# A recommendation tower on one core: the last table lookup in two steps, grams interleaved with the layers, extra matmuls in two waits

### Which function is being tuned?

```python
e = jnp.stack([tbl_0[ids[:, 0]], tbl_1[ids[:, 1]], ...], axis=1)
combined = jnp.concatenate([dense[:, None, :], e], axis=1)          # 512 x 27 x 128
interactions = jnp.einsum('bfd,bgd->bfg', combined, combined)
z = jnp.concatenate([dense, interactions[:, iu, ju]], axis=1)       # iu, ju: above the diagonal
h = jnp.concatenate([z, dense], axis=1)
h = jnp.maximum(h @ W_top1 + b_top1, 0.0)                           # 607 -> 512
h = jnp.maximum(h @ W_top2 + b_top2, 0.0)                           # 512 -> 256
y = h @ W_top3                                                      # 256 -> 1
```

### What was edited?

The ninth lookup is done in two steps, for tile 0's 128 samples and then for the other 384, in a PSUM bank each of the layers' tile; two of the second step's 24 matmuls stand ahead of gram 0 and 22 are spread over its 32 steps, and ScalarE copies the two parts apart. The grams go step by step, with single matmuls of the layers between the steps: the pair products of tile t - 1 from step 13 on in grams 1 and 2, the dense part of tile 1 in gram 2, and that of the last tile in gram 3. ScalarE takes both halves of the ReLUs of tiles 0 to 2, VectorE copies fewer groups ahead of the first gram's transposition. Six float32 matmuls of the identity by itself, whose result nobody reads, stand behind the last gram, and two behind the last pair transposes.

```diff
+KEEP = 6
+KEEP_MORE = 2
+        found_first_ps = layer_ps[:, 2, 0:P]
+        found_others_ps = layer_ps[:, 3, 0:(TILES - 1) * P]
...
+            def look_up_first_tile(j):
+                for part in range(PARTS):
+                    wait_for_part(j, part)
+                    for c in range(VC):
+                        if part == 0:
+                            pe.wait_ge(onehot_ready, VC * j + c + 1)
+                        last = pe.matmul(found_first_ps, part_of(j, part, c), onehot[:, j % HOTS, c, 0:P],
+                                         start=(part == 0 and c == 0), stop=(part == PARTS - 1 and c == VC - 1))
+                last.then_inc(found, 1)
+
+            def look_up_other_tiles(j, steps):
+                for i in steps:
+                    part, c = i // VC, i % VC
+                    last = pe.matmul(found_others_ps, part_of(j, part, c), onehot[:, j % HOTS, c, P:TILES * P],
+                                     start=(i == 0), stop=(i == PARTS * VC - 1))
+                    if i == PARTS * VC - 1:
+                        last.then_inc(found, 1)
+
+            def gram_step(t, q):
+                for k in range(QUADS):
+                    one = cols[:, t, Q * k + q, :]
+                    last = pe.matmul(gram_rows[Q * k:Q * (k + 1), q, 0:G], one, one[:, 0:G], start=True, stop=True)
+                if q == Q - 1:
                     last.then_inc(gram_done, 1)
...
+            def beside_gram(i, q, count, first):
+                span = Q - first
+                return range(i + count * max(q - first, 0) // span, i + count * max(q + 1 - first, 0) // span)
...
+            def keep_warm(count):
+                for _ in range(count):
+                    pe.matmul(turned[:, 1, 0, :], identity[:], identity[:], start=True, stop=True)
...
-            pe.wait_ge(cols_zeroed, 1)
+            steps = PARTS * VC
+            look_up_first_tile(RESIDENT - 1)
+            transposes(1, 3)
+            look_up_other_tiles(RESIDENT - 1, range(2))
             pe.wait_ge(found_copied, RESIDENT)
-            first, second = range(0, C1 // 2), range(C1 // 2, C1)
-            gram_part(0, range(0, 8))
-            transposes(1, 3)
-            gram_part(0, range(8, 16))
+            wait_for_tile(0)
+            for q in range(Q):
+                gram_step(0, q)
+                look_up_other_tiles(RESIDENT - 1, beside_gram(2, q, steps - 2, 0))
             transposes(1, 4)
-            gram_part(0, range(16, 24))
             transposes(2, 0)
-            gram_part(0, range(24, Q))
-            layer1_dense(0)
-            transposes(2, 1)
-            gram_part(1, range(0, 16))
-            turn_pairs(0)
-            gram_part(1, range(16, 24))
-            transposes(2, 2)
-            layer1_pairs(0, first)
-            gram_part(1, range(24, Q))
-            layer1_pairs(0, second)
+            layer1_dense(0, range(C1))
+            pe.wait_ge(found_copied, RESIDENT + 1)
+            wait_for_tile(1)
+            for q in range(Q):
+                gram_step(1, q)
+                if q == 2:
+                    transposes(2, 1)
+                if q == 7:
+                    turn_pairs(0)
+                if q == 9:
+                    transposes(2, 2)
+                layer1_pairs(0, beside_gram(0, q, C1 * CHUNKS, 13))
...
-            layer1_dense(3)
             transposes(3, 3)
             transposes(3, 4)
-            gram_part(LAST, range(Q))
+            wait_for_tile(LAST)
+            for q in range(Q):
+                gram_step(LAST, q)
+                if q >= 12 and q % 4 == 0 and q < 28:
+                    layer1_dense(LAST, range((q - 12) // 4, (q - 8) // 4))
+            keep_warm(KEEP)
             turn_pairs(LAST)
-            layer1_pairs(LAST, range(C1))
+            keep_warm(KEEP_MORE)
+            layer1_pairs(LAST, range(C1 * CHUNKS))
...
-            relu_h1(0)
+            relu_h1(0, both)
             copy_groups([(2, 3), (2, 4)])
-            relu_h2(0)
+            relu_h2(0, both)
...
-            copy_groups([(1, 3), (1, 4), (2, 0)])
+            copy_groups([(1, 3)])
             turn_gram(0)
             halve_gram(0)
-            copy_groups([(2, 1), (2, 2)])
+            copy_groups([(1, 4), (2, 0), (2, 1), (2, 2)])
             turn_gram(1)
-            relu_h1(0)
             copy_groups([(2, 3), (2, 4)])
             halve_gram(1)
-            relu_h2(0)
```

More of the change, by code:

```diff
@@ L47 @@
 BANKS = 2
+PARTS = 3
 WARM = 13
+KEEP = 6
+KEEP_MORE = 2
 BANK = 512
@@ L239, in transposes, with part_of, wait_for_part @@
                 last.then_inc(group_turned[b], 1)
+            def part_of(j, part, c):
+                b = j % TABLES
+                upper = slice(2 * c * D + 1, 2 * (c + 1) * D, 2)
+                return (table_halves[:, b, upper], rest_halves[:, b, upper], low[:, b, c * D:(c + 1) * D])[part]
+            def wait_for_part(j, part):
+                if part == 0:
+                    pe.wait_ge(table_landed[j], 32)
+                elif part == 1:
+                    pe.wait_ge(rest_ready, j + 1)
+                else:
+                    pe.wait_ge(low_ready, j + 1)
             def look_up(j):
@@ L245, in look_up @@
                     pe.wait_ge(found_copied, j - 1)
[L246 to L258, removed]
-                last.then_inc(found, 1)
[L261 to L272, removed]
+                for part in range(PARTS):
+                    wait_for_part(j, part)
+                    for c in range(VC):
+                        if part == 0:
+                            pe.wait_ge(onehot_ready, VC * j + c + 1)
+                        last = pe.matmul(found_ps[j % 2], part_of(j, part, c), onehot[:, j % HOTS, c, :],
+                                         start=(part == 0 and c == 0), stop=(part == PARTS - 1 and c == VC - 1))
@@ new lines, in look_up_other_tiles, with wait_for_tile @@
+            def look_up_other_tiles(j, steps):
[5 more added lines that the diff above has]
+                        last.then_inc(found, 1)
+            def wait_for_tile(t):
+                if t > 0:
+                    pe.wait_ge(gram_turned, t)
+                for b in range(BANKS):
+                    pe.wait_ge(group_copied[b], uses(t, NG, b))
@@ L288, in layer1, with layer1_dense, layer1_pairs @@
                                  start=start and n % 2 == 0, stop=stop, skip_group_check=True)
-            def layer1_dense(t):
+            def layer1_dense(t, ns):
                 pe.wait_ge(w1d_summed, 1)
[L294 to L297, removed]
+                for n in ns:
+                    if t > 0 and n % 2 == 0:
+                        pe.wait_ge(h1_relued[n // 2], t)
                     layer1(n, w1ds, dense_t[:, t, :], start=True)
[L300 to L306, removed]
+            def layer1_pairs(t, steps):
+                for i in steps:
+                    n, c = i // CHUNKS, i % CHUNKS
+                    if i == 0:
+                        pe.wait_ge(w1p_landed, 16)
+                        pe.wait_ge(pairs_copied, t + 1)
+                    last = layer1(n, w1p[:, c, :], pairs[:, t % 2, c, :], stop=(c == CHUNKS - 1))
+                    if n % 2 == 1 and c == CHUNKS - 1:
                         last.then_inc(h1_done[n // 2], 1)
+            def beside_gram(i, q, count, first):
+                span = Q - first
+                return range(i + count * max(q - first, 0) // span, i + count * max(q + 1 - first, 0) // span)
             def layer2(t, ns):
@@ L328, in layer3 @@
                 last.then_inc(y_done, 1)
+            def keep_warm(count):
+                for _ in range(count):
+                    pe.matmul(turned[:, 1, 0, :], identity[:], identity[:], start=True, stop=True)
             pe.wait_ge(identity_ready, 1)
-            for _ in range(WARM):
-                pe.matmul(turned[:, 1, 0, :], identity[:], identity[:], start=True, stop=True)
+            keep_warm(WARM)
             for j in range(RESIDENT):
@@ L337, in _ @@
                     transposes(t, k)
-                look_up(j)
-            pe.wait_ge(cols_zeroed, 1)
+                if j < RESIDENT - 1:
+                    look_up(j)
+            steps = PARTS * VC
+            look_up_first_tile(RESIDENT - 1)
+            transposes(1, 3)
+            look_up_other_tiles(RESIDENT - 1, range(2))
             pe.wait_ge(found_copied, RESIDENT)
-            first, second = range(0, C1 // 2), range(C1 // 2, C1)
-            gram_part(0, range(0, 8))
-            transposes(1, 3)
-            gram_part(0, range(8, 16))
+            wait_for_tile(0)
+            for q in range(Q):
+                gram_step(0, q)
+                look_up_other_tiles(RESIDENT - 1, beside_gram(2, q, steps - 2, 0))
             transposes(1, 4)
-            gram_part(0, range(16, 24))
             transposes(2, 0)
-            gram_part(0, range(24, Q))
-            layer1_dense(0)
-            transposes(2, 1)
-            gram_part(1, range(0, 16))
-            turn_pairs(0)
```

(78 more changed lines are left out.)

### Where does the old version spend its time?

One profiled execution on the slowest core, in us unless ns is written; L12 is line 12 of the kernel. 1 busy time (PEld: TensorE's weight loads), 2 busy tenths in 40 slices (PEclk: granted clock), 3 DMA queues, 4 the chain that ended last, 5 costly groups with the idle time before them and its releaser, 6 DMA issues.

```text
span 120.0 us, 3513 instructions
## 1 busy us (share of the span) xinstructions
PE 104.5 (87%) x1558; PEld 72.2 (60%) x1558; DVE 66.8 (56%) x126; ACT 34.4 (29%) x51; POOL 66.0 (55%) x75
## 2 busy tenths in 40 slices
PE   4968999999999999999698759999999996416993
PEld 4933545454545545454287649988987975415990
DVE  4089999999999999950034604911354223070022
ACT  4111566270707172433310312401241241001200
POOL 2777776777767777677777677776740000000000
PEclk9999999999999999999999999999999999995589
DMA  1799999999797999212122222221220000000000
GB/s 53 244 260 297 260 260 261 257 261 230 193 238 199 274 250 252 75 44 59 51 49 71 49 57 57 49 66 49 62 53 0 5 0 0 5 0 5 3 0 1
DMA packets 5736, 13.80 MB, mean 115 GB/s; under 512 B 1845, under 2 KB 1845, under 8 KB 5721
## 3 DMA queue, kind: packets, MB, share of 16 engines
q1 hardware_dynamic: 3544, 9.11, 28.8%
q0 software_dynamic: 2176, 4.46, 15.1%
HBM read 13.57 MB, written 0.00 MB: 113 GB/s over the span
## 4 chain that ended last, share of the span: by engine, by line
PE 75%; DVE 12%; issue 6%; DMA 4%; ACT 1%; SPq 0%; DVEq 0%
PE gram L253 13%; PE gram L257 13%; PE layer_ps L287 12%; PE gram L249 12%; PE gram L271 11%; PE layer_ps L318 6%; PE turned L238 5%; DVE grams L500 5%; DMA ids_wide<-small_ids 4%; DVE onehot L515 2%; PE layer_ps L281 2%; PE layer_ps L327 2%; DVE cols L402 2%; DVE rest L525 1%; DVE h L486 1%
## 5 line engine op out<-in xcount | busy, mean ns | idle before, releaser
L219 POOL DMA_INDIRECT rows<-table,ids_sb x68 | 65.2, 959 | 21.8 <-issue 20.4
L515 DVE TENSOR_SCALAR onehot<-ids,row_number 125x512 bf16<-125x512 f16 x72 | 23.3, 392 | 4.1 <-ACT ids L438 4.1
L271 PE MATMUL gram<-cols 128*32 128x28 f32 x1024 | 13.4, 196 | 6.8 <-issue 4.8
L249 PE MATMUL gram<-onehot,table 125*128 125x512 bf16 x72 | 17.0, 379 | 1.0 <-DMA table<-table 1.0
L402 ACT COPY cols<-turned 128x512 f32<-128x512 f32 (+1 forms) x14 | 13.1, 950 | 15.0 <-PE turned L238 15.0
L253 PE MATMUL gram<-onehot,rest 125*128 125x512 bf16 x72 | 17.0, 379 | 0.3 <-DVE rest L525 0.3
L257 PE MATMUL gram<-onehot,low 125*128 125x512 bf16 x72 | 17.0, 379 | 0.0
L271 PEld LDWEIGHTS gram<-cols 128*32 128x32 f32 x1024 | 11.2, 109 | 9.7 <-issue 7.9
L443 ACT COPY cols<-gram 128x512 f32<-128x512 f32 x9 | 9.6, 1064 | 24.2 <-PE gram L257 24.2
L287 PE MATMUL layer_ps<-pairs,w1p 126*128 126x128 f32 x96 | 14.6, 316 | 0.9 <-ACT pairs L432 0.9
L402 DVE COPY cols<-turned 128x512 f32<-128x512 f32 (+1 forms) x6 | 5.6, 939 | 16.9 <-PE turned L238 16.9
(11 more groups left out here) (33 smaller groups left out, 55.2 us busy)
## 6 DMA issues: line engine op xcount, KB each, us to landing
table<-table SPq DMA_DIRECT2D x9, 448.0 KB
ids_wide<-small_ids SPq DMA_DIRECT2D x9, 256.0 KB, 7.0
rows<-table,ids_sb POOLq DMA_INDIRECT x68, 6.1
w1p<-w_pairs SPq DMA_DIRECT2D x1, 756.0 KB
w1d<-w_dense SPq DMA_DIRECT2D x1, 512.0 KB, 7.1
w2s<-w SPq DMA_DIRECT2D x1, 512.0 KB, 11.5
table<-table SPq DMA_DIRECT2D x9, 52.0 KB
dense_sb<-dense SPq DMA_DIRECT2D x1, 256.0 KB, 7.7
```

Source lines behind the costliest of these rows:

```text
L219: pool.indirect_dma_start(rows[:, t, n, :], None, tables[n], bass.IndirectOffsetOnAxis(ap=ids_sb[:, t, f - 1:f].bitcast(U32), axis=0)).the ...
L249: pe.matmul(found_ps[j % 2], table_halves[:, j % TABLES, 2 * c * D + 1:2 * (c + 1) * D:2], onehot[:, j % HOTS, c, :], start=(c == 0), stop ...
L271: last = pe.matmul(gram_rows[Q * k:Q * (k + 1), q, 0:G], one, one[:, 0:G], start=True, stop=True)
L515: dve.tensor_scalar(onehot[:, j % HOTS, c, :], ids16[0:VP, j % 2, :], row_number[:, c:c + 1], None, ALU.is_equal).then_inc(onehot_ready, 1)
```

### What were the times without the change?

| what | value |
|---|---|
| median of 3 runs (lowest, highest) | 122.92 us (122.47, 124.51) |
| profiled execution, its own time | 121.84 us |
| its span in the trace | 120.0 us |
| TensorE busy, matmuls (weight loads) | 104.5 us, 87% (72.2 us, 60%) |
| VectorE, ScalarE, GpSimd busy | 56%, 29%, 55% |
| chain that ended last, by engine | TensorE 75%, VectorE 12%, issue 6%, DMA 4%, ScalarE 1% |
| one part of one lookup in that chain, 8 matmuls of 512 columns | 1.73 us |
| the 68 gathers, median from issue to landing | 6.1 us |
| first record of each gram 0, 1, 2, 3 on TensorE | 59.72, 67.33, 79.49, 101.25 us |

### What was predicted before the run?

The prediction took TensorE to bound the kernel, busy 87% of the span; savings of 2 (join), 3 (grams) and 2.9 us (tail) were to turn 122.9 into 115.0 us, range 112.0 to 118.5.

### Did it help?

The kernel now needs 1.8% more time.

The changed kernel takes 125.03 us (124.68 to 125.10) beside 122.81 us (122.47 to 124.51) of the kernel before on the same chip: 1.0185 times as long, 95% interval 1.0151 to 1.0218. It is slower, and the forecast was 115.0 us.

The account below looks back on a forecast made before the run.

Parts of the forecast that it names:

- the last lookup costs roughly 1 us more for 24 more matmuls: Lookup joining gram 0: price of doing the last lookup in two steps, roughly 1 us by the lookup's rate.
- gram 1 starts about 2 us earlier: Join of lookup and grams: copy wait of 1.15 us and pauses inside gram 0 go, worth 2 us.
- Long layer matmuls between the gram's give instructions time: Grams 1 and 3: pauses of 1.18 and 1.93 us shrink or go; with smaller waits at the seams, 3 us.
- Holding the clock in the tail: After the last gram: eight matmuls in two waits keep the clock from falling to half, worth 2.9 us.
- The strongest way to the other side: Whole kernel: clock falls anyway, pauses move, layer 2 waits, extra microsecond stays; about 123.5 us, no chance of its own.
- late ReLUs: Layer 2, in the contrary case: it waits for ScalarE's doubled ReLUs; no size of its own.
- the second step's extra microsecond: Last lookup, in the contrary case: the cost of 24 more matmuls, roughly 1 us, stays.

### Why was the prediction wrong?

The step that failed is the price of the interleaving. The prediction counted a matmul put between gram steps at its time in a stream, and put nothing for leaving a gram and coming back. A visit costs about 0.24 us beyond the work that it streams, 0.33 where the visitor is a float32 pair product.

The main cause: the change takes TensorE away from a gram about 60 times, for mostly one matmul each. A gram's matmuls hold 32 weight columns and the visitors 128, and each visit pays for two changes of width. With the same work in blocks, about ten visits, the kernel took 116.75 us and not 125.03, inside the range that the prediction gave. With the 22 visitors of gram 0 cut to 32 columns, in the same places and over the same 384 streamed columns, the gram fell from 10.77 to 6.60 us, and the kernel took 120.75 us; with 64 columns the gram took 11.10. So it is the change of width that costs: with 32 columns the gram's weights were loaded while the visitor streamed, with 128 only from 0.27 us after the visitor's start.

The price can be read from the changed kernel's trace. From one start to the next, 8 records of a gram between visitors take 0.20 us and 16 take 0.26, so 8 more cost 0.065 and a fixed 0.13 is left. A lookup matmul of 384 columns takes 0.163 us in a row of eight and 0.27 alone, which leaves 0.105. Together they are about 0.24 us a visit, which is also what gram 0 gained for each visit that went when its visitors were put in twos (2.63 us for 11), and what separates a visitor of 128 columns from one of 32. For gram 0 that gives 22 x 0.24 + 22 x 0.163 + 256 x 0.0081 = 10.9 us, beside 10.77.

This matches a rule of the Trainium skill, page TensorEngine Tiling (Array Packing), Tiling Modes, Key Properties: changing the tiling mode, not just the tile, drains the engine. The runs agree, since visitors of 64 and of 128 columns pay and visitors of the gram's own 32 do not, and they add the price: 0.24 us for going and coming back, 0.33 for a float32 pair product. Whether TensorE has to empty or only the weight loading is held up, the records do not separate.

Point by point:

- *Spread in the first gram, the last lookup costs roughly 1 us more for 24 more matmuls, and gram 1 starts about 2 us earlier.* This failed, because the visitors were priced at the rate of a stream. In a block such a price holds, and it is less than 1 us: the two steps stream as many columns as the one did, and took 1.34 + 0.42 + 3.68 = 5.44 us instead of 3 x 1.73 = 5.19, and gram 1 started at 65.24 instead of 67.33 us. Spread one by one, the same matmuls started gram 1 at 68.85.
- *Long layer matmuls between the gram's give instructions time, so the pauses go, for 3 us with the seams.* The pauses did go: TensorE's waits with no releaser at and inside the grams were 4.8 us before, the 1.15 us wait for a copy among them, and 0.2 after. But the visits that removed them cost more than they gave: the stages of grams 1 to 3 grew by 0.92 + 3.15 + 0.43 = 4.5 us. In blocks the pauses came back, 0.97 and 1.28 us the longest, and those three stages took 38.57 us, where they had taken 38.46. So the 3 us were to be had in neither form. With the visitors in twos gram 1 had no pause and took 8.69 us, in blocks 9.24; the kernel before needed 8.49 with its pause of 1.18 us.
- *Holding the clock in the tail is worth 2.9 us and costs nothing.* Right: from the last gram's transposition to the end 14.21 us became 11.39, and without the eight matmuls the kernel took 2.3 us more, 127.37 us.
- *The strongest way to the other side.* It named a falling clock, moved pauses, late ReLUs and the second step's extra microsecond, for 123.5 us. The first three did not happen, and the last measured 0.25 us in a block. A price of the interleaving itself was not considered, so that this figure came near the measured time is luck.

The kernel before had already shown a part of it. In the chain that ended last, four transposes between two lookups and four between two parts of gram 0 stand as:

```profile
52.95 0.44 PE turned L238 x4
...
60.67 0.59 PE turned L238 x4
```

The same work took 0.15 us longer as a visitor, and what the gram lost on its return comes on top.

### What carries over to other kernels?

Between matmuls of different weight widths count the switches, and price each way out and back as a fixed cost (0.24 to 0.33 us here) beside the streamed work; interleave in few, large pieces. A filler that is to cover another limit, as the pauses here, pays only if it covers more than its switches cost, and a visitor of the same width paid next to nothing. A wait of some 2.5 us on another engine can be filled with matmuls that nobody reads, if the trace shows the clock falling behind it.

### What did the runs show of the hardware?

- A visitor of the gram's own width costs little more than its stream: with 32 columns the 22 visitors and the gram took 6.60 - 0.74 = 5.86 us without the pause, beside 22 x 0.163 + 256 x 0.0081 = 5.66 us of streamed work. With 64 columns the same took 11.10 us, with 128 it took 10.77.
- Runs of tiny matmuls go at different paces. In the kernel with blocks 128 records took 1.58 and 1.76 us in gram 0, 12 and 14 ns each, and 1.21 us at the head of gram 3, 9.5 ns each; in pieces of 8 and 16 the step is 8.1 ns. With the pauses this looks like instructions arriving too slowly, but what fetches them was not tried and stays open.
- The 24 records of the last pair products took 5.36 us in the kernel before, 4.42 in the changed kernel without the extra matmuls and 2.92 at full clock. That the shorter pause in the last gram made the clock fall later is not shown: over the span the granted clock was 0.986 in that profiled execution, but 0.973 in the three others of the same kernel, beside 0.972 in the profile of the kernel before.
